# Second attention with its output heads on the partitions, in 32-column parts, in place of an output turned by TensorE

### What is the reference?

```python
scores = jnp.where(mask[:, None, :, :] == 0, NEG, scores)
attn = jax.nn.softmax(scores, axis=-1)
out = jnp.einsum('bhqk,bhkd->bhqd', attn, v)          # 16 heads of 8
out = out.transpose(0, 2, 1, 3).reshape(xq.shape[0], -1, D)
return jnp.einsum('bsd,ed->bse', out, wo)
...
h = x + mha(xn, xn, xn, tgt_mask, sa_wq, sa_wk, sa_wv, sa_wo)
h = h + mha(hn, encoder_output, encoder_output, src_mask, ca_wq, ca_wk, ca_wv, ca_wo)
```

### Which lines change?

The values are now the stationary operand. Per pair of sequences, 16 products write the heads' outputs with the head columns on the partitions, 32 partitions (four heads) at a time, each pair of heads padded with zeros; eight more products with a constant table of ones (`head_of`) write each head's row sum to all of its eight partitions. VectorE takes the reciprocal of 128x128 sums and multiplies, straight into `o1T`. The steps ON are gone from the lists of TensorE and ScalarE, and the other steps keep their order. To make room, some constant tables share memory with other buffers, and those of the tail are loaded later, by a DMA of their own.

```diff
-    PV-0.0 DN-1 QK-4 S-1.1 PT-1.0 RK QK-5 PV-1.0 S-1.2 PT-1.1 ON-1.0 V-1 W-0.0 PV-1.1 W-1.0 S-1.3 ON-1.1 PT-1.2
-    W-1.1 QK-6 PV-1.2 S-0.1 QK-7 ON-1.2 PT-1.3 W-1.2 V-2 PV-1.3 S-0.2 XN-2.0 QK-8 ON-1.3 QK-9 W-1.3 PT-0.1 XN-2.1
-    S-0.3 PV-0.1 XN-2.2 QK-10 XN-2.3 PT-0.2 QV-2 W-0.1 QK-11 PV-0.2 V-3 S-2.0 PT-0.3 W-0.2 QK-12 PV-0.3 S-2.1 PT-2.0
-    QK-13 PV-2.0 S-2.2 ON-2.0 PT-2.1 W-0.3 PV-2.1 W-2.0 S-2.3 ON-2.1 PT-2.2 W-2.1 QK-14 PV-2.2 QK-15 ON-2.2 PT-2.3
-    W-2.2 PV-2.3 ON-2.3 W-2.3
+    PV-0.0 DN-1 QK-4 S-1.1 PT-1.0 RK QK-5 PV-1.0 S-1.2 PT-1.1 V-1 W-0.0 PV-1.1 W-1.0 S-1.3 PT-1.2 W-1.1 QK-6 PV-1.2
+    S-0.1 QK-7 PT-1.3 W-1.2 V-2 PV-1.3 S-0.2 XN-2.0 QK-8 QK-9 W-1.3 PT-0.1 XN-2.1 S-0.3 PV-0.1 XN-2.2 QK-10 XN-2.3
+    PT-0.2 QV-2 W-0.1 QK-11 PV-0.2 V-3 S-2.0 PT-0.3 W-0.2 QK-12 PV-0.3 S-2.1 PT-2.0 QK-13 PV-2.0 S-2.2 PT-2.1 W-0.3
+    PV-2.1 W-2.0 S-2.3 PT-2.2 W-2.1 QK-14 PV-2.2 QK-15 PT-2.3 W-2.2 PV-2.3 W-2.3
...
-        v1 = sb("v1", [P, TILES, 2, NC0, 2, D1 + 1])
-        inv1 = sb("inv1", [P, H])
-        o1, o1T = sb("o1", [P, P]), sb("o1T", [P, P])
+
+        v1 = sb("v1", [P, TILES, 2, NC0, 2, 2 * D1])
+        head_of = sb("head_of", [P, 2, 2, 2 * D1])
+        inv1, o1T = sb("inv1", [P, P]), sb("o1T", [P, P])
...
+            nc.gpsimd.memset(head_of[:], 0.0).then_inc(s_init, 1)
+            pool.wait_ge(s_init, 5)
             for cc in range(2):
-                nc.gpsimd.memset(v1[cc * S:(cc + 1) * S, :, :, :, cc, D1:D1 + 1], 1.0).then_inc(s_init, 1)
-            pool.wait_ge(s_init, 6)
+                nc.gpsimd.memset(head_of[cc * S:(cc + 1) * S, :, 0, cc * D1:(cc + 1) * D1], 1.0).then_inc(s_init, 1)
+            pool.wait_ge(s_init, 7)
...
-                                ins = nc.scalar.copy(v1[cc * S:(cc + 1) * S, :, b, :, cc, 0:D1],
+                                ins = nc.scalar.copy(v1[cc * S:(cc + 1) * S, :, b, :, 0, cc * D1:(cc + 1) * D1],
                                                      src[b * S:(b + 1) * S, :, :, cc])
...
-                    elif kind == "ON":
-                        a, t = step[1:]
-                        after(act, "pe_on", ia, TILES * (a - 1) + t)
-
-                        if t or a > 1:
-                            after(act, "pe_w1", ia, tile(a, t) - 1)
-                        elif not is_zero(ia):
-                            after(act, "pe_w1", ia - 1, 2 * TILES - 1)
-                        done(nc.scalar.copy(o1T[:], work[:, 0:P]), "act_on")
...
-                        o = turn[:, 0, 0:H * (D1 + 1)].rearrange("p (h d) -> p h d", h=H)
-                        link(nc.vector.reciprocal(inv1[:], o[:, :, D1]), "A")
-
-                        if t or a > 1:
-                            after(dve, "pe_on", ia, TILES * (a - 1) + t - 1)
+                        link(nc.vector.reciprocal(inv1[:], turn[:, 0, P:2 * P]), "A")
+
+                        if tile(a, t):
+                            after(dve, "pe_w1", ia, tile(a, t) - 1)
                         elif not is_zero(ia):
-                            after(dve, "pe_on", ia - 1, 2 * TILES - 1)
-                        done(nc.vector.tensor_tensor(o1[:].rearrange("p (h d) -> p h d", h=H), o[:, :, 0:D1],
-                                                     inv1[:].unsqueeze(2).to_broadcast([P, H, D1]), ALU.mult), "dve_on")
+                            after(dve, "pe_w1", ia - 1, 2 * TILES - 1)
+                        done(nc.vector.tensor_tensor(o1T[:], turn[:, 0, 0:P], inv1[:], ALU.mult), "dve_on")
...
-                            for j in range(NC0):
-                                for b in range(2):
-                                    w = 2 * (D1 + 1)
-                                    ins = nc.tensor.matmul(turn[b * S:(b + 1) * S, 0, j * w:(j + 1) * w],
-                                                           probT[:, j, b * S:(b + 1) * S],
-                                                           v1[:, t, b, j].rearrange("p c d -> p (c d)"), start=True, stop=True)
+                            if is_zero(ia):
+                                pe.wait_ge(s_init, 7)
+
+
+                            def head_columns(table, odd):
+
+                                return table[:, 2 * D1 * odd:2 * D1 * (odd + 2)]
+
+                            sums = head_of[:].rearrange("p n z d -> p (n z d)")
+                            for odd in range(2):
+                                for k in range(NC0 // 2):
+                                    nc.tensor.matmul(turn[32 * k:32 * k + 32, 0, P:2 * P], head_columns(sums, odd), probT[:, 2 * k + odd],
+                                                     start=not odd, stop=True, skip_group_check=True)
+                            for b in range(2):
+                                for odd in range(2):
+                                    for k in range(NC0 // 2):
+                                        pair = v1[:, t, b, 2 * k:2 * k + 2].rearrange("p n z d -> p (n z d)")
+                                        ins = nc.tensor.matmul(turn[32 * k:32 * k + 32, 0, b * S:(b + 1) * S], head_columns(pair, odd),
+                                                               probT[:, 2 * k + odd, b * S:(b + 1) * S],
+                                                               start=False, stop=True, skip_group_check=True)
                             done(ins, "pe_pv1")
...
-                            after(pe, "act_on", ia, TILES * (a - 1) + t)
+                            after(pe, "dve_on", ia, TILES * (a - 1) + t)
...
-                        after(pe, "dve_on", ia, TILES * (a - 1) + t)
-                        done(nc.tensor.transpose(work[:, 0:P], o1[:], ident_s[:]), "pe_on")
```

More of the change, by code:

```diff
@@ L59 @@
     RN-1.0 RN-1.1 HX XN-1.0 RN-1.2 V-0 XN-1.1 HN RN-1.3 XN-1.2 LD UP-0 UP-1 XN-1.3 UP-2 UP-3 S-0.0 QV-1 KM-1 PT-0.0
[L60 to L63, removed]
+    LG PV-0.0 S-1.0 PT-1.0 S-1.1 PT-1.1 V-1 S-1.2 W-1.0 PT-1.2 S-1.3 W-1.1 PT-1.3 RN-2.0 S-0.1 V-2 XN-2.0 W-1.2
+    RN-2.1 RN-2.2 S-0.2 PT-0.1 W-1.3 XN-2.1 RN-2.3 XN-2.2 PV-0.1 XN-2.3 S-0.3 PT-0.2 QV-2 KM-2 PV-0.2 V-3 PT-0.3
+    S-2.0 PV-0.3 PT-2.0 LN-0 LN-1 S-2.1 PT-2.1 LN-2 S-2.2 W-2.0 PT-2.2 S-2.3 W-2.1 PT-2.3 W-2.2 ST LN-3 W-2.3
     """,
@@ L128, in bank_uses @@
             n += 1
-        if s[0] in ("W", "XN", "ON", "RK"):
+        if s[0] in ("W", "XN", "RK"):
             uses[(s, 0)] = "work"
@@ L232, in build @@
         both = sb("both", [P, TILES, E], BF16)
-        below_s, below_b, ones_b = sb("below_s", [P, P]), sb("below_b", [P, P], BF16), sb("ones_b", [P, P], BF16)
+        below_s, below_b, ones_b = acc[:, 0], sb("below_b", [P, P], BF16), sb("ones_b", [P, P], BF16)
         ranks, ranked = sb("ranks", [P, TILES, E]), sb("ranked", [P, 2, TILES, E])
@@ L238, in build @@
             sb(n, [P, TILES]) for n in ("top1", "top2", "keymax", "gap", "e2", "den", "g1", "g2"))
-        route_s = sb("route_s", [P, 8 + 64 + 64 + tiles + 2 * (tokens // P)])
+        route_s = sb("route_s", [P, 8 + 2 * (tokens // P)])
         r_first = route_s[:, 0:8]
-        r_full, r_upto = route_s[:, 8:72], route_s[:, 72:136]
-        r_tile = route_s[:, 136:136 + tiles]
-        r_dst = route_s[:, 136 + tiles:].rearrange("p (g k t) -> p g k t", k=2, t=TILES)
+        r_dst = route_s[:, 8:].rearrange("p (g k t) -> p g k t", k=2, t=TILES)
+        late_s = part_m[:, 1, 0:64 + 64 + tiles]
+        r_full, r_upto, r_tile = late_s[:, 0:64], late_s[:, 64:128], late_s[:, 128:]
         more = part_s[:].rearrange("p n g -> p (n g)")[:, 0:E * 64].rearrange("p (e k) -> p e k", e=E)
@@ L249, in build @@
         used, ends = sb("used", [P, E]), sb("ends", [P, E])
-        owner = sb("owner", [P, tiles])
+        owner = k1_flat[:, 2 * tiles * E:(2 * E + 1) * tiles]
         skipped = k1_flat[:, tiles * E:2 * tiles * E].rearrange("p (j e) -> p j e", e=E)
-        before_j = sb("before_j", [P, tiles])
-        tile_id, tile_exp = sb("tile_id", [P, tiles], I32), sb("tile_exp", [P, tiles], I32)
+        before_j = k1_flat[:, (2 * E + 1) * tiles:(2 * E + 2) * tiles]
+        tile_id, tile_exp = (m[:].rearrange("p t k -> p (t k)")[:, 0:tiles] for m in (m1_s, m2_s))
         dst, ends_i = sb("dst", [P, 4], I32), sb("ends_i", [P, E], I32)
@@ L286, in build @@
             ("pe_xc", 2), ("pe_qk", 2 * NC0), ("pe_v", TILES), ("pe_s0", TILES), ("pe_s1", 2 * TILES), ("pe_pt0", 2 * TILES), ("pe_pt1", 4 * TILES),
-            ("pe_pv0", 2 * TILES), ("pe_pv1", 2 * TILES), ("pe_on", 2 * TILES), ("pe_w0", TILES), ("pe_w1", 2 * TILES),
+            ("pe_pv0", 2 * TILES), ("pe_pv1", 2 * TILES), ("pe_w0", TILES), ("pe_w1", 2 * TILES),
             ("pe_xn", 2 * TILES), ("pe_qv", 6), ("pe_h3", 1), ("pe_lg", 1), ("pe_rk", 1), ("pe_up", HC), ("pe_dn", 1),
             ("act_xc", 2), ("act_v", TILES), ("act_exp0", TILES), ("act_exp1", 2 * TILES), ("act_pt0", 2 * TILES), ("act_pt1", 4 * TILES), ("act_ot", 2 * TILES),
-            ("act_on", 2 * TILES), ("act_xn", 2 * TILES), ("act_q1", 2), ("act_v1", 2), ("act_h3", 1),
```

(41 more changed lines are left out.)

### What does the profiler show before the change?

The page is one execution under the profiler, slowest core; times in us unless marked ns, Lnnn a source line. Parts: engine busy times, 40 slices in busy tenths (PEclk is TensorE's granted clock), DMA queues, the critical chain, the costliest instruction groups (busy, mean ns, idle before and its releaser), DMA issues.

```text
span 2006.2 us, 57126 instructions
## 1 busy us (share of the span) xinstructions
PE 1777.6 (89%) x21732; PEld 1260.5 (63%) x21732; DVE 1478.4 (74%) x2928; ACT 1196.1 (60%) x2609; POOL 1013.3 (51%) x962
## 2 busy tenths in 40 slices
PE   5889999898989898989899989898988767999990
PEld 2546666665656565656566656565656545999990
DVE  4768787877878787979696968787876534777772
ACT  0457666766666666666666666666667552555540
POOL 3445555555554555555554546464644232555554
PEclk7889999999999898989898999898989878999995
DMA  6432222222222222222222222222220202432227
GB/s 169 98 79 50 69 58 73 70 64 67 66 67 65 72 57 72 57 72 57 72 57 71 63 66 68 61 68 61 71 52 10 96 12 60 119 103 72 71 58 252
DMA packets 131818, 147.69 MB, mean 74 GB/s; under 512 B 44496, under 2 KB 101456, under 8 KB 131280
## 3 DMA queue, kind: packets, MB, share of 16 engines
q1 hardware_dynamic: 110736, 115.88, 23.3%
q0 software_dynamic: 8448, 17.45, 2.7%
q10 hardware_dynamic: 12368, 10.71, 1.6%
HBM read 47.89 MB, written 26.89 MB: 37 GB/s over the span
## 4 chain that ended last, share of the span: by engine, by line
PE 55%; DVE 18%; issue 7%; ACT 7%; POOL 7%; DMA 3%; SPq 2%; POOLq 0%; ACTq 0%; DVEq 0%
PE banks L1289 6%; PE turn L1148 6%; PE turn L1120 5%; PE banks L1063 5%; PE banks L1054 5%; PE banks L1105 4%; DVE rowmax L830 4%; DVE prob L835 4%; POOL k L548 4%; PE work L1158 3%; PE banks L1276 3%; PE work L1276 3%; PE banks L1227 3%; PE banks L1087 2%; ACT probT L635 2%
## 5 line engine op out<-in xcount | busy, mean ns | idle before, releaser
L830 DVE TENSOR_REDUCE rowmax<-banks 128x16 f32<-128x1024 f32 x192 | 233.2, 1215 | 163.0 <-PE banks L1098 117.6
L623 ACT ACTIVATE prob<-prob 128x1024 f32<-128x1024 f32 x192 | 203.0, 1058 | 158.4 <-DVE prob L835 158.4
L635 ACT COPY probT<-turn 128x512 f32<-128x512 f32 x384 | 206.8, 589 | 63.8 <-PE turn L1120 62.9
L835 DVE TENSOR_TENSOR prob<-banks,rowmax 128x1024 f32<-128x1024 f32 x192 | 235.0, 1224 | 6.6
L523 POOL TENSOR_TENSOR prob<-prob,rowinv 128x1024 f32<-128x1024 f32 x64 | 121.6, 1899 | 201.4 <-DVE rowinv L851 201.3
L1120 PEld LDWEIGHTS turn<-ident_s,prob 128*128 128x128 f32 x1536 | 178.3, 146 | 71.2 <-ACT prob L623 38.8
L557 POOL DMA_INDIRECT queue<-packed,slot x128 | 128.6, 1005 | 183.2 <-DVE slot L934 151.9
L1120 PE MATMUL turn<-ident_s,prob 128*128 128x128 f32 x1536 | 211.4, 282 | 5.1 <-POOL prob L523 4.6
L616 ACT COPY v<-banks 64x512 f32<-64x512 f32 (+1 forms) x320 | 152.1, 495 | 91.4 <-PE banks L1063 88.3
L573 POOL DMA_INDIRECT parts<-residual,dst x136 | 134.6, 990 | 133.4 <-DVE residual L1003 129.8
L517 POOL TENSOR_TENSOR qk<-qk,part_m 128x512 f32<-128x512 f32 x128 | 161.2, 1275 | 59.2 <-DMA part_m<-part_s 59.0
(11 more groups left out here) (149 smaller groups left out, 3795.9 us busy)
## 6 DMA issues: line engine op xcount, KB each, us to landing
part_m<-part_s SPq DMA_DIRECT2D x512, 128.0 KB, 2.4
prob<-queue SPq DMA_DIRECT2D x136, 65.0 KB, 1.9
k<-parts SPq DMA_DIRECT2D x32, 256.0 KB, 4.1
x_s<-in_x SPq DMA_DIRECT2D x16, 256.0 KB, 3.2
c_s<-in_ctx SPq DMA_DIRECT2D x16, 256.0 KB, 3.4
residual<-in_x SPq DMA_DIRECT2D x16, 256.0 KB, 2.9
m_s<-in_m SPq DMA_DIRECT2D x32, 128.0 KB, 3.0
base<-acc ACTq DMA_DIRECT2D x16, 256.0 KB, 3.6
```

Of the source, the lines that this page charges most:

```text
L623: done(nc.scalar.activation(pr, pr, ACT.Exp, scale=float((D1 if a else D0) ** -0.5)), stream("act_exp", a))
L635: done(nc.scalar.copy(probT[:, 4 * half:4 * half + 4], turn[:, half, :]), stream("act_pt", a))
L830: link(nc.vector.tensor_reduce(rowmax[:], sc, AX.X, ALU.max), "A" if a else "Z")
L835: done(nc.vector.tensor_tensor(pr, sc, rowmax[:].unsqueeze(2).to_broadcast([P, H, S]), ALU.subtract), stream("dve_sub", a))
```

### How long did it take before?

| | |
|---|---|
| median of 3 runs | 2002.59 us (2002.2 to 2004.92) |
| profiled execution, its time | 2007.91 us |
| its span | 2006.2 us |
| TensorE busy in the span | 1777.6 us (89%) |
| VectorE busy | 1478.4 us (74%) |
| ScalarE busy | 1196.1 us (60%) |
| GpSimd busy | 1013.3 us (51%) |
| from 700 to 1100 us: TensorE, VectorE, ScalarE, GpSimd busy | 374.29, 317.33, 269.68, 214.87 us |
| granted TensorE clock from 700 to 1100 us | 0.95 |
| chain that ended last | TensorE 55%, VectorE 18%, issue 7%, ScalarE 7%, GpSimd 7%, DMA 3% |

### What was predicted before the run?

TensorE was taken to set the pace, busy 374 of 400 us mid-run (VectorE 317). Sum: 2002.6 - 18 - 10 + 25 + 40 = about 2040 us; predicted 2038 us, range 1985 to 2090.

### Did it help?

The edit cost 0.93% of the run time.

The changed kernel took 2021.96 us (median of 4 runs, 2019.75 to 2025.57), the kernel before 2003.68 us beside it: a ratio of 1.0093 (95% interval 1.0076 to 1.0111), 18 us slower.

What follows compares the result with a forecast made beforehand.

Steps and rivals of the forecast that it cites:

- The reciprocal's length: VectorE's reciprocal over 128 elements per row instead of 16: 0.87 us, 0.62 us more each, 80 us over 128 tiles.
- What of it reaches the end: Next turn of probabilities needs the bank: half the tiles or more stall 0.3 to 0.6 us, 40 us in sum.
- Later at the scores: Other place where tiles may stall 0.3 to 0.6 us after the longer reciprocal, within the same 40 us.
- The product, +25 us forecast: TensorE's product, 48 passes for 32: 70 us more at 35 ns a pass, or near 1.1 us each; 25 us taken.
- No turn, -28 us forecast: 128 turns of the heads removed from TensorE: 18 us of busy time and some 10 us of idle time saved.
- The rival: 32-column parts four abreast at 1.0 us a product, reciprocals in VectorE's idle time: 1980 us; chance of faster 0.23.

### Why was the prediction right, and which terms were off?

The forecast was slower, 2038 us with a range of 1985 to 2090; the kernel took 2021.96 us against 2003.68 us, 0.93% slower. The main cause is VectorE's reciprocal, which now covers 128 elements on each partition in place of 16 and takes 946 ns in place of 245. With the reciprocal alone cut back to 16 elements, the changed kernel ran at 0.9823 of the kernel before instead of 1.0093, and with the reciprocal alone lengthened in the kernel before, that one ran at 1.0319. The other two parts of the change, taken apart, are a gain of 37 us (no turn) and about nothing (the product). In sum: 2003.7 - 37 + 1 + 54, about 2022 us. These three are steps from one kernel to the next, so they add up by construction; in the kernel before, the same lengthening cost more (3.2%, 64 us) than in the changed one.

- **The reciprocal's length.** It was worked out as 0.87 us from 178 ns for 4 elements and 245 ns for 16; it took 946 ns. From 16 to 128 elements it grew by 701 / 112 = 6.3 ns per element, where the multiplication beside it grows by about 1.0 (292 ns for 128 elements, 681 ns for another one of 512). So 90 us more reciprocal (31.3 to 121.0 us) came on VectorE, as against the 80 us forecast. The Trainium skill, "VectorE: DVE Perf Modes", section "First, the fixed hardware budget", says that the reciprocal is an iterative divide in the pipe with a repeat count of 8; the trace shows it dear per element, about 6 times the multiplication; the repeat count itself no run here shows.
- **What of it reaches the end.** The forecast had 40 us, from stalls where the next turn of the probabilities needs the bank; the runs showed 54 us. The mechanism was right: that wait grew from 0.2 to 37.4 us, 67 times of 128, and when the halves were turned in the other order, so that the bank was needed second, the changed kernel went from 1.0093 to 0.9939 of the kernel before. The same order brought 0.5% in the kernel before and 0.3% with the short reciprocal, so some 1.0 to 1.3% of those 1.5% are the wait for the bank. The term was too small because it counted only stalls: with the wait for the bank gone, the long reciprocal still costs 28 us. Between the two kernels with the halves reversed, long against short, the profiled spans differ by 29.2 us, and only 7.0 us of that is idle time of TensorE, though the projection waits 26.1 us for the multiplication instead of 13.2 us, since other waits shrank. The other 22.2 us are longer busy time for the same products, at a mean granted clock of 0.944 against 0.955; that fits the clock by an estimate (1719.9 x 0.955 / 0.944 is 20 us more). Why the clock is lower beside the long reciprocal was not tried. In the kernel before, at a granted clock that hardly changed (0.931 to 0.932), the same lengthening cost 56.4 us of idle time and 3.1 us of busy time. Later at the scores, the other place that the forecast named, the wait for VectorE hardly grew (37.4 to 38.1 us from the kernel before to the changed one).
- **The product, +25 us forecast: this step failed.** The forecast had left open whether a pass with 128 rows of weights keeps 35 ns or shrinks with its columns, and took a value in between. The pass got shorter: 48 passes of 32-column weights hold TensorE for 1.02 us where 32 passes of 64 columns held it for 1.05 us, 21 ns a pass in place of 33. In the runs, the changed kernel with the short reciprocal and the kernel before without the turn differ by this product (and the placing of tables that comes with it), and by 0.06%. The 32 passes over the values start in 0.56 us, 17.5 ns apart on average. A full-width pass of 128 moved columns takes 109 ns (eight turns of probabilities in 0.87 us, in the chain of the kernel before), so one of 64 would take some 54 ns by an estimate, three times as long, which fits column parts that run side by side. The Trainium skill, "TensorEngine Tiling (Array Packing)", sections "Available Configurations" and "Key Properties", lists four tiles of 128 rows by 32 columns that load and multiply independently of each other. The trace agrees: the passes start 17.5 ns apart, where one alone would take some 54 ns by the estimate.
- **No turn, -28 us forecast: too small.** With only the 128 turns of the heads' output and the copies behind them removed, the kernel before ran at 0.9817, 37 us less. The forecast had split the term as 18 us of busy time and 10 us of waits. The waits did not go: TensorE's idle time stayed about where it was (232.4 against 228.6 us). The waits before the turn and the projection fell together from 23.7 to 13.5 us, but those before the turn of the normalized rows grew from 29.9 to 35.8 us and those before the scores' bias product from 58.1 to 63.6 us. All of the gain is busy time, 40.7 us less. Of this, 22.7 us are groups with unchanged work, such as the scores (141.2 to 135.3 us) and the values' projection (151.9 to 147.9 us), at a mean granted clock of 0.947 against 0.931; what is left for the turn itself, 18 us, is the size forecast. So the 22.7 us that came with the higher clock were missing from the sum, and the changed kernel has them too: its groups with unchanged work add up to 21.8 us less than before (1873.8 to 1852.0 us), at 0.945.
- **The sum.** The terms came to about 2040 us (given as 2038), 18 us too high: the product was 24 us and the turn 9 us on the high side, and the reciprocal, 14 us on the low side, took part of that back. So the direction was forecast for the right reason, but 35 us slower was forecast and 18 us measured, and that the total came as near as it did owes something to errors of opposite sign. The rival, four column parts abreast with the reciprocal in VectorE's idle time (1980 us), held in its first half only: the product did run so, but the reciprocal did not fall into idle time.

### What carries over to other kernels?

Putting sums on the partitions by a matmul with ones saves a turn, but it also turns 16 reciprocals per row into 128, each head's eight times over. Price the operations that follow a layout change per element and by their own rows: here the arithmetic that was copied along (54 us) cost more than the turn that was saved (37 us). And when two steps share a bank, ask which half of the later one could be filled first: here the opposite order of two halves, with no other work, made a slower change (1.0093) a faster one (0.9939); 0.3 to 0.5% of that came with this order beside a short reciprocal too.

### What did the runs show of the hardware that I had not expected?

- The order of steps alone moved the granted clock. The kernel before with its halves in the other order had 14.5 us less busy TensorE time for the same instructions, at a granted clock of 0.939 against 0.931, and ran at 0.9946. Where the clock dips can be seen in the kernel before: from 720 to 770 us of its trace it was 1.00, and in the stretch from 790 to 800 us, in which TensorE was busy for 6.99 of 10 us, it was 0.70 (1.00 is 2.4 GHz). With the turn alone removed, the stretch with the like share of work, from 780 to 790 us (6.15 us busy), had 0.83. Why the dip is shallower there was not tried. The two stretches (us, PE, PEld, DVE, ACT, POOL busy, granted clock, DMA share, GB/s), the kernel before first:

```profile
790.00:800.00 10.00, 6.99 (x49) 4.13 (x48) 3.58 (x12) 5.35 (x18) 7.63 (x10) 0.70 0.49 132
```
```profile
780.00:790.00 10.00, 6.15 (x46) 3.35 (x44) 3.50 (x11) 5.55 (x19) 6.98 (x9) 0.83 0.56 150
```

- Passes with 128 rows and 32 columns of weights started 17.5 ns apart with 64 moved columns, the same as the 18 ns of the first attention's passes of 64 rows and 64 columns.
